# Causal masking of transposed attention scores: from masking matmuls to zeroing the exponentials on GpSimd

## The edit

The matmul that added a mask to each diagonal block of the scores is gone. The exponentials of such a block are computed without a mask, and GpSimd then zeroes the entries of future keys in `probs`, with one `affine_select` for both heads of a unit (128 partitions x 2 x 128). The value product and the adds of these 8 units wait for it, on a new semaphore.

```diff
+OWN = [u for u, (c, j, q0) in enumerate(ST) if q0 == P * j]
+def struck_with(u):
+    return sum(v <= u for v in OWN)
...
 # GpSimd, in the loop over slots
+                        if kind == "st" and h == 1 and u in OWN:
+                            pool.wait_ge(blocks_taken, 2 * (NU * m + u + 1) + 2)
+                            pool.sem_inc(passed, 1)
+                            at = ST[u][2] - HALF * ST[u][0]
+                            block_of_two = probs[:, u % RING, :, at:at + P]
+                            pool.affine_select(block_of_two, block_of_two, pattern=[[0, 2], [1, P]], compare_op=ALU.is_ge,
+                                               fill=0.0, base=0, channel_multiplier=-1).then_inc(future_struck, 1)
                         if kind != "add":
                             continue
...
+                        if u in OWN:
+                            pool.wait_ge(future_struck, len(OWN) * m + struck_with(u))
                         if u == 0:
-                            pool.wait_ge(blocks_taken, 2 * NU * m + 2 + 2)
...
 # VectorE, the adds
-                                dve.wait_ge(blocks_taken, 2 * NU * m + 1 + 2)
+                                dve.wait_ge(future_struck, len(OWN) * m + 1)
...
+                            if u in OWN:
+                                dve.wait_ge(future_struck, len(OWN) * m + struck_with(u))
...
 # TensorE
-                            made = pe.matmul(o, k_low[1 - par][h][rows_k, j * P:(j + 1) * P],
-                                             q_max[1 - par][h][rows_k, q0:q0 + w], start=False, stop=not own)
-                            if own:
-                                made = pe.matmul(o[:, 0:P], identb[:, :], masks[:, :], start=False, stop=True)
-                            made.then_inc(blocks_out, 1)
+                            pe.matmul(o, k_low[1 - par][h][rows_k, j * P:(j + 1) * P],
+                                      q_max[1 - par][h][rows_k, q0:q0 + w], start=False, stop=True).then_inc(blocks_out, 1)
...
                             pe.wait_ge(blocks_taken, 2 * (NU * m + u + 1) + 2)
+                            if u in OWN:
+                                pe.wait_ge(future_struck, len(OWN) * m + struck_with(u))
                             for g in range(2):
                                 made = pe.matmul(ps[HD * g:HD * (g + 1), CTX_BANK[c], at:HALF], vals[1 - par][:, j, g, :],
```

More of the change, by code:

```diff
@@ L171, in program @@
         identb = sb("identb", [P, P], BF16)
-        masks = sb("masks", [P, P], BF16)
         row_masks = sb("row_masks", [P, HALF], BF16)
@@ L347, in program @@
         blocks_out, blocks_taken = sem("blocks_out"), sem("blocks_taken")
+        future_struck = sem("future_struck")
         tops_ready, misc_out, misc_taken = sem("tops_ready"), sem("misc_out"), sem("misc_taken")
@@ L583, in step @@
                             pool.sem_inc(passed, 1)
-                    for kind, _, u in slots(prev, this):
+                    for kind, h, u in slots(prev, this):
                         if kind == "low":
@@ L856, in _ @@
             dve.tensor_copy(identb[:, :], ident[:, :])
-            dve.tensor_copy(masks[:, :], masks32[:, 1, :])
             dve.memset(row_masks[:, 0:HALF - P], 0.0)
@@ L1420, in step @@
                             o = ps[:, 4 + h, 0:w]
-                            own = q0 == P * j
                             rows_k = slice(0, HD + 1) if h == 0 else slice(0, P)
```

## The computation

```python
scores = jnp.einsum('bhqd,bhkd->bhqk', q, k) * scale
causal = jnp.tril(jnp.ones((s, s), dtype=bool))
scores = jnp.where(causal, scores, -jnp.inf)
attn = jax.nn.softmax(scores, axis=-1)
ctx = jnp.einsum('bhqk,bhkd->bhqd', attn, v)
```

## The kernel as it stood

| | |
|---|---|
| median of 3 runs | 2742.65 us (2736.76 to 2743.04) |
| the profiled execution | 2730.13 us |
| its span in the trace | 2728.3 us |
| mean granted TensorE clock | 0.898 |
| busy: TensorE matmuls | 2241.5 us (82%) |
| busy: VectorE | 2120.8 us (78%) |
| busy: GpSimd | 1240.5 us (45%) |
| busy: ScalarE | 1156.3 us (42%) |
| masking matmuls (line 1428) | 512 |

### Its profile

The page is one execution under the profiler, slowest core; times in us unless marked ns, Lnnn a source line. Parts: engine busy times, 40 slices in busy tenths (PEclk is TensorE's granted clock), DMA queues, the critical chain, the costliest instruction groups (busy, mean ns, idle before and its releaser), DMA issues.

```text
span 2728.3 us, 45425 instructions
## 1 busy us (share of the span) xinstructions
PE 2241.5 (82%) x11094; PEld 1340.8 (49%) x11094; DVE 2120.8 (78%) x3781; ACT 1156.3 (42%) x1889; POOL 1240.5 (45%) x1058
## 2 busy tenths in 40 slices
PE   3649999879665999987966599998795669999789
PEld 1235565547323555554732455554572245555456
DVE  4868888769496888876948688886794878888678
ACT  3413443337541434344743144443574323434266
POOL 2545555433253646543324465554333455656232
PEclk8779999879886999987978699998797879999889
DMA  1000000001000000000100000000110000000011
GB/s 57 0 23 5 5 8 4 0 20 41 11 0 23 5 9 4 4 1 26 37 9 0 23 5 9 4 4 1 31 31 9 0 24 5 9 8 0 8 29 33
DMA packets 36374, 35.81 MB, mean 13 GB/s; under 512 B 4008, under 2 KB 31120, under 8 KB 36240
## 3 DMA queue, kind: packets, MB, share of 16 engines
q1 hardware_dynamic: 36240, 34.27, 4.3%
HBM read 32.16 MB, written 2.10 MB: 13 GB/s over the span
## 4 chain that ended last, share of the span: by engine, by line
PE 56%; DVE 17%; issue 11%; ACT 8%; POOL 5%; DVEq 1%; ACTq 1%; DMA 0%; POOLq 0%; SPq 0%
PE ps L1441 8%; PE ps L1455 6%; PE ps L1226 5%; PE ps L1423 5%; PE ps L1227 5%; PE ps L1228 5%; DVE state L968 4%; PE ps L1425 4%; PE ps L1342 3%; DVE ps L1078 3%; PE ps L1296 2%; POOL bx L540 2%; PE ps L1497 2%; ACT q_split L752 2%; PE ps L1254 2%
## 5 line engine op out<-in xcount | busy, mean ns | idle before, releaser
L769 ACT ACTIVATE probs<-ps 128x512 f32<-128x512 f32 (+3 forms) x768 | 351.0, 488 | 490.7 <-PE ps L1428 257.5
L614 POOL TENSOR_TENSOR prob_sums<-prob_sums,probs 128x512 f32<-128x512 f32 (+3 forms) x256 | 237.5, 928 | 309.8 <-ACT probs L769 297.9
L1455 PE MATMUL ps<-k_high,q_split 128*128 128x512 f32 (+3 forms) x768 | 320.6, 434 | 61.4 <-POOL k_high L486 34.9
L1441 PE MATMUL ps<-probs,vals 128*64 128x512 f32 (+3 forms) x1536 | 325.4, 509 | 0.0
L1423 PE MATMUL ps<-q_split,k_high 128*128 128x512 f32 (+3 forms) x768 | 307.1, 400 | 21.6 <-ACT probs L769 15.3
L1455 PEld LDWEIGHTS ps<-k_high,q_split 128*128 128x128 f32 x768 | 155.4, 204 | 248.6 <-issue 113.5
L1078 DVE CUSTOM_DVE_ANT_0 ps<-ps,row_masks 128x128 f32<-128x128 f32 (+3 forms) x512 | 245.4, 497 | 34.4 <-PE ps L1455 33.1
L1425 PE MATMUL ps<-q_max,k_low 65*128 65x512 f32 (+7 forms) x768 | 269.2, 351 | 0.0
L576 POOL TENSOR_TENSOR roped<-turned 128x1024 f32<-128x1024 f32 x64 | 155.5, 2430 | 238.6 <-DVE turned L1052 225.7
L540 POOL TENSOR_TENSOR bx<-du,b_rows 128x1024 f32<-128x1024 f32 x64 | 169.4, 2658 | 199.2 <-ACT b_rows L714 163.1
L968 DVE TENSOR_TENSOR_SCAN state<-decay,bx 128x1024 f32<-128x1024 f32 x64 | 207.3, 3239 | 42.1 <-POOL bx L540 42.1
(11 more groups left out here) (232 smaller groups left out, 4980.9 us busy)
## 6 DMA issues: line engine op xcount, KB each, us to landing
w<-in_w SPq DMA_DIRECT2D x128, 128.0 KB, 2.1
w_pair<-in_w_pairs SPq DMA_DIRECT2D x36, 256.0 KB, 2.6
xin<-in_x SPq DMA_DIRECT2D x5, 512.0 KB, 3.9
out<-acc SPq DMA_DIRECT2D x4, 512.0 KB, 4.0
pos<-in_c_pos SPq DMA_DIRECT2D x1, 512.0 KB, 5.0
v_w<-in_v_w SPq DMA_DIRECT2D x1, 512.0 KB
o_w<-in_o_w SPq DMA_DIRECT2D x1, 512.0 KB
v_b<-in_v_b SPq DMA_DIRECT2D x1, 512.0 KB
```

The lines of the kernel that those rows point to most:

```text
L614: pool.tensor_tensor(total, before, probs[:, u % RING, 1, at:HALF], ALU.add).then_inc(p_added, 1)
L769: act.activation(probs[:, u % RING, h, q0 - HALF * c:HALF], ps[:, 4 + h, 0:w], ACT.Exp, scale=SCALE).then_inc(blocks_taken, 1)
L1441: made = pe.matmul(ps[HD * g:HD * (g + 1), CTX_BANK[c], at:HALF], vals[1 - par][:, j, g, :], probs[:, u % RING, g, at:HALF], start=(j == 0 ...
L1455: pe.matmul(o, q_split[par][h][:, i * P:(i + 1) * P], k_high[par][h][:, k0:k0 + w], start=True, stop=True).then_inc(scores_out, 1)
```

## Forecast, written ahead of the run

The prediction took TensorE to set the pace in the attention steps. A loss of 76 us over 28 steps less 23 us saved left about +50 us; a little off for slack gave 2785 us, range 2738 to 2835 us.

## On the chip

The edit cost 5.0% of the run time.

The kernel with the change takes 2878.23 us (median of 4 runs, 2873.02 to 2885.09) against 2742.85 us before (4 runs): a ratio of 1.0501, 95% interval 1.0479 to 1.0523. It is slower by 135 us, where +42 us was forecast.

A forecast was written before the change was run, and what follows sets the result against it.

The forecast's parts named there:

- The masks free 23 us of TensorE, 0.7 us in each step: Attention steps: removing 16 masks of 0.045 us each frees about 0.7 us of TensorE, about 23 us over 32 head pairs.
- The first value product starts 2.4 us later, since GpSimd keeps program order: Start of a step: unit 0's strike, estimated at 0.6 us, follows two k_high copies, delaying the first value product 2.4 us.
- 0.4 us are won back, and the weight split adds 0.7 us: Later waits recover some 0.4 us; at the step's end an add and the last strike delay the weight split about 0.7 us.
- 28 steps lose 2.7 us each, less 0.7 us for the masks: Steps carrying a new head pair: each loses 2.4 - 0.4 + 0.7 = 2.7 us, 76 us in all, against 23 us saved.
- The little that was taken off the sum for slack: Whole kernel: a small unspecified deduction from about +50 us, for slack that the profile rows do not show.
- 32 pairs gain from the removal: All 32 head pairs: each was credited with the mask removal, about 0.7 us of TensorE, about 23 us in total.

## Looking back

### Why the prediction had the right sign and less than a third of the loss

A strike is the `affine_select` with which GpSimd zeroes the future keys of one unit, eight of them for each pair of heads. The change makes the kernel slower because it puts GpSimd's first strike of each step behind GpSimd's rotation copies, and TensorE's first value product behind that strike. TensorE then stands idle for 2.9 us in each of 28 steps, 82 us in all, and around the idle stretch its granted clock falls to 0.50 for some microseconds. Two runs show it. With only that one strike of eight kept, and the rest of the diagonal blocks neither masked nor struck, the kernel took 2838.1 us, +3.7%, where with no mask and no strike at all it took 2720.7 us. With all eight strikes and the idle stretch filled with 12 useless matmuls, which kept the clock at 1.00 and left the first product where it was, it took 2817.5 us, 61 us less than the change (51 us between the two profiled executions).

Point by point:

- *The masks free 23 us of TensorE, 0.7 us in each step.* The total is borne out, the working only in part. Taking the masks out of the old kernel and putting nothing in gave a ratio of 0.9933, 18 us with an interval of 11 to 26; but a step became only 0.31 us shorter, and the two profiled spans differ by 7 us. In the later part of a step TensorE only came to wait longer for VectorE's row maxima (25.8 us before, 37.2 us then).
- *The first value product starts 2.4 us later, since GpSimd keeps program order.* The mechanism was right and the size nearly so: 18.38 us after a step's first projection instead of 15.76, 2.6 us. The strike itself took 0.41 us where 0.6 was estimated, and the 0.37 us between copy and strike were left out. That GpSimd was busy 45% of the time said nothing of it: where the strike was due, GpSimd had a row of copies to finish.
- *0.4 us are won back, and the weight split adds 0.7 us.* The trace of the change has 24 waits for the split, 24.8 us, so 1.0 us each. What was won back was more than 0.4 us: with the idle stretch filled, the part of a step behind the first product took 28.3 us, the wait for the split included, against 28.6 us before.
- *28 steps lose 2.7 us each, less 0.7 us for the masks.* This is the step that failed. The sum, 2.0 us a step, counts only delays, and prices all work behind the delay as before. With the idle stretch filled a step was 46.65 us against 44.32 before, +2.3 us, so the delays alone were forecast to 0.3 us. The change itself has 48.38 us in the first sequence: the other 1.7 us (2.0 us over all four sequences) are the same matmuls at the lower clock. In 8 us behind the first product 23 to 36 TensorE instructions passed, with the filling 37 to 44. The little that was taken off the sum for slack had no row behind it, and the delays that were measured came to more than the sum, not to less.
- *32 pairs gain from the removal.* The last step of each sequence, which carries no new pair, was put down as a small gain. In the first sequence it takes 6.5 us longer, 82.17 instead of 75.63 us from the last row-maximum product to the first expert activation, and in all four together 23 us. With one strike of the eight kept it was 73.6 to 74.5 us, so the growth came with the other seven strikes; through which of the waits among strikes, adds and the normalization of the next sequence no run isolated.

So the parts are, counted in the traces over all four sequences: 116 us in the 28 steps that carry a new pair and 23 us in the 4 last steps; together 139 us, beside 143 us between the two profiled spans.

The delay was seen ahead of time, and its size; that TensorE comes back slow from the idle stretch was left out. The Trainium skill has the pattern under "TensorE: Matmul & The Clock Gate", in the section "HAM oscillation — how this bites in real kernels": a wait (there for a DMA) that comes round with every tile throttles the clock again in every tile, and the price is paid as many times. The trace agrees: the granted clock behind the first product was 0.58 to 0.79 in all seven steps of the first sequence, 1.00 with the wait filled.

Two more runs show what a repair would have to move. With the first two strikes ahead of the copies, the idle stretch was gone, and the low clock but for three stretches of 3.4 us in the 28 steps (clock 1.00 in the first sequence, first product at 15.4 us), but the time was 2812.6 us: TensorE, now early, waited up to 1.9 us for the weight split, which GpSimd does behind its last strikes. With the split moved ahead of the last two strikes as well the kernel took 2770.4 us, a ratio of 1.0117, with steps of 44.88 us. The same strikes, with them and the split in other places of GpSimd's order, thus cost 31 us instead of 135, and still do not pay for the masks that they replace: a mask takes 0.04 us of TensorE, and a strike 0.46 us of GpSimd (the mean in the change) at hand-overs that other engines wait for.

### What to carry to other kernels

Work moved to a little-used engine is priced by what stands ahead of it in that engine's program order at the moment when it is due, not by the engine's share of busy time. Where the consumer is TensorE at its full clock, count a new idle stretch twice, once for its length and once for the slower matmuls behind it (here 2.9 us idle and 1.7 to 2.0 us of slower matmuls in a step); filling the stretch with useless matmuls measures the second part by itself. And when one hand-over is repaired, look for the next one in line before the gain is counted.

### What the runs showed of the hardware that was not expected

- Around an idle stretch of 2.9 us (2.9 to 3.2) the granted clock fell to 0.50, in each of 28 steps, between 2.8 us before the first product and 1.9 us behind its start; 12 matmuls of 128x512 in bfloat16 in its place, whose records cover 2.54 us, held it at 1.00 in all of them.
- The clock fell without a long idle stretch too. With the first two strikes early and the others behind adds, it went to 0.50 at 280.9 us and stayed there for 6.8 us, though no wait of TensorE in the 10 us before was longer than 0.45 us and all of them came to 1.3 us. No run was made on the cause.
- The same strike of 128x256 took 0.41 us in 196 of its 256 places with the two early strikes; the first strike of a step, ahead of the copies, took 1.05 us and the fourth 1.39 us, both while VectorE was in subtractions over 64x1024 (mean 0.589 us in that run, 0.457 us in the change). No run was made on the cause.
